# Twelve of sixteen x3 tiles turned by transposing DMAs out of memory, four tiles at a time

## The chip, the cores and the metric

The kernel runs on the eight cores of one Trainium2 chip. Each core works on one of eight batch rows and computes the whole layer for it; the cores exchange nothing. The metric is the device time of the slowest core, in microseconds, as a median over runs. TensorE (PE) multiplies, VectorE (DVE) and ScalarE (ACT) work on its results, GpSimd (POOL) and SyncE (SP) issue DMAs here. DRAM is the memory outside the core, SBUF the core's own, PSUM the banks that TensorE writes.

## The reference

For each batch row, x is 2048 tokens by 2048 features, and a token normalization stands before and after each of the two blocks:

```python
x = x + _layernorm(attn(_layernorm(x), W_q, W_kv, W_o))
x = x + _layernorm(ffn(_layernorm(x), W_fc, W_proj))

# attn: q, kv = x @ W.T per head of 128; rfft of both, each normalized to length 1,
#       cumulative sum of kv over the tokens, product, inverse fft, then @ W_o.T
# ffn:
w1 = _ternary_weight(W_fc, 64)                # 8192 x 2048, groups of 64 weights
h = jnp.square(jax.nn.relu(x @ w1.T))
hn = _rms_norm(h)
return hn @ _ternary_weight(W_proj, 64).T     # 2048 x 8192
```

## The kernel before

The kernel has three long stages, written as one program for each engine, with semaphores between them. The order on an engine is the order in which its program is written.

The first stage (to about 604 us) makes q and kv and leaves the attention's values in `vals`, 16 feature blocks by 2048 tokens in bf16, in the SBUF region `regB`.

The second stage (about 604 to 868 us) is the one that the change touches. It goes over 16 token tiles t of 128 tokens. For each tile TensorE multiplies `vals` by W_o in four column blocks o of 512 (line 486, 16 matmuls a block, 64 a tile, six PSUM banks in turn; the first eight blocks are mixed by the list `YF`). VectorE takes statistics of each block (L716), ScalarE makes the root of the variance (L958, L960), VectorE adds the residual in four pieces of 512 columns and gives x2 (L739; this is also what frees the PSUM banks), takes statistics of x2 (L746 to L756), ScalarE makes the second root (L964 to L968) and writes the normalized x3 in bf16 (L974) into one of two buffers `x3b`. The third stage needs x3 with features on the partitions, so it is turned: TensorE transposes it in 16 blocks of 128x128 (`turn_x3`, L463) into two PSUM banks, and ScalarE copies both to `x3T` (`turn_evac`, L953). `x3T` lies in the same bytes as `vals`. The turn of tile t-1 stands behind the matmuls of tile t on TensorE, and ahead of the second root of tile t on ScalarE. At t = 9, 11 and 13 the weights of the third stage's first three row blocks are prepared too: VectorE sums a block of weights (L662) and TensorE sums across partitions (L470) between column blocks 1 and 2 of that tile.

SyncE in this stage waits for the end of x2 (L739) of each tile, stores x2 to memory (`x2_scr`, L1101) and loads the residual x of tile t+2 (L1092, `xres_load`) into the buffer just used. VectorE's x2 of tile t waits for that load, for the store of x2 of tile t-2, and for x3 of tile t-2.

The third stage computes h = relu(x3 @ w1)^2 for 64 row blocks m by four groups g of 512 tokens (L505; list `FF`, which begins with (0,0), (0,1), (0,2), (1,0), (1,1), (1,2), (0,3)), with x3T of group g as the moving operand. Tile 15 is turned behind its fourth block. Then the last multiplication (L538) runs to the end. GpSimd loads the raw weights of both.

Of the kernel before, what the change touches and what calls it, by code (L numbers as in the profile page):

```python
# [9 lines left out]
BF16 = mybir.dt.bfloat16  # L10
# [4 lines left out]
P = 128  # L15
D = 2048
SEQ = 2048
T = 512
# [6 lines left out]
DMA = 16  # L25
# [55 lines left out]
def evac_count(a, act):  # L81

    return sum(on_act(job) == act for job in FILLS[:a + 1])
# [50 lines left out]
PIECE_AT = {pc: n for n, l in PIECES.items() for pc in l}  # L134


def scale_fills():


    out = []  # L140
    for t in range(NT):
        if t in PRE_AT:
            out.append(("s", PRE_AT[t]))
        if t:
            out += [("t", t - 1, 0), ("t", t - 1, 1)]
    for n in range(len(FF)):
        if n == T15_AT:
            out += [("t", 15, 0), ("t", 15, 1)]
        out += [("s", i) for i in sc_at(n)]
    for v in range(64):  # L150
        if v and rms_at(v - 1):
            out.append(("r", v - 1))
    return out


def sc_at(n):

    return [i for i in range(3, NFC) if TS[i][0] == "f" and PIECE_AT[("red", i)] + 2 == n]


def rms_at(v):
    q, t = divmod(v, 16)
    return q < 3 and t % 3 == q


RMS = [v for v in range(64) if rms_at(v)]
AUX2 = scale_fills()
AUX2_NO = {x: b for b, x in enumerate(AUX2)}


def turned(b):

    return sum(x[0] == "t" for x in AUX2[:b + 1])


def build_nc():
    nc = bass.Bass("TRN2", target_bir_lowering=False)
# [9 lines left out]
    out = nc.dram_tensor("out", [SEQ, D], F32, kind="ExternalOutput").ap()  # L187

    wo_scr = nc.dram_tensor("wo_scr", [4, P, 16, T], BF16, kind="Internal").ap()
    x2_scr = nc.dram_tensor("x2_scr", [SEQ, D], F32, kind="Internal").ap()  # L190
    h2_scr = nc.dram_tensor("h2_scr", [NT, P, NM, P], BF16, kind="Internal").ap()
    f_scr = nc.dram_tensor("f_scr", [NT, P, 3, T], F32, kind="Internal").ap()

    es = ExitStack()
    with es:
        def sem(name):
            return es.enter_context(nc.semaphore(name))
# [21 lines left out]
        s_zl, s_zr, s_zn, s_x3 = sem("x3_ln"), sem("x3_rstd"), sem("x3_nmr"), sem("x3_made")  # L219
        s_x2s = [sem(f"x2_stored{i}") for i in range(2)]  # L220
        s_a2, s_a2A = sem("aux2_filled"), sem("x3_turned")

        s_tl = [sem(f"tern_loaded{i}") for i in range(3)]
        s_tG, s_tA = sem("tern_sign"), sem("tern_abs")
# [37 lines left out]
        def mb(kb, n):  # L262
            return mf(kb, n // 2).bitcast(BF16)

        def bank(i):
            return pall[:, i * 512:(i + 1) * 512]
# [46 lines left out]
        x3b = [mb(16 + 4 * i, 2048).rearrange("p (j c) -> p j c", j=16) for i in range(2)]  # L313
        x2t = [mf(56 + 8 * i, 2048) for i in range(2)]
        x3T = vals
# [51 lines left out]
        def tensor_program(pe):  # L367
# [41 lines left out]
            def norm_q(s):  # L409
                pe.wait_ge(s_sq, s + 1)  # L410
                pe.wait_ge(s_lk, s + 1)
                pe.matmul(bank(4), blk64, sqq[:, 0, :], start=True, stop=True).then_inc(s_nq, 1)
# [44 lines left out]
            def turn_x3(t):  # L457
                pe.wait_ge(s_x3, t + 1)
                for half in range(2):
                    b = AUX2_NO[("t", t, half)]  # L460
                    aux2_free(b)
                    for k in range(8):
                        h = pe.transpose(turn_view(6 + b % 2, half)[:, k, :], x3b[t % 2][:, 8 * half + k, :], ident)  # L463
                    h.then_inc(s_a2, 1)

            def scale_sum(i):
                b = AUX2_NO[("s", i)]
                aux2_free(b)
                pe.wait_ge(s_red, i + 1)
                pe.matmul(bank(6 + b % 2)[:, 0:P], blk4, gs[i % 2][:, :], start=True, stop=True).then_inc(s_a2, 1)  # L470

            for n, (t, o) in enumerate(YF):
                if o == 0:
                    pe.wait_ge(s_val, 28 + t // 4 + 1)
                if n < 4:
                    pe.wait_ge(s_evp, 124 + n + 1)
                elif n == 4:
                    pe.wait_ge(s_lq, NS)
                elif n == 5:
                    pe.wait_ge(s_auxA, evac_count(len(FILLS) - 1, True))  # L480
                    pe.wait_ge(s_auxD, evac_count(len(FILLS) - 1, False))
                else:
                    pe.wait_ge(s_yf, Y_FREE[n - 6])
                pe.wait_ge(s_wo[o], DMA)
                for k in range(16):
                    h = pe.matmul(bank(n % 6), vals[:, k, t * P:(t + 1) * P], woq[:, o, k, :],  # L486
                                  start=(k == 0), stop=(k == 15))
                h.then_inc(s_y, 1)
                if n == 0:
                    norm_q(NS - 1)  # L490
                if o == 1 and t in PRE_AT:
                    scale_sum(PRE_AT[t])
                if o == 3 and t:
                    turn_x3(t - 1)

            for n, (m, g) in enumerate(FF):
                pe.wait_ge(s_to, TS_NO[("f", m)] + 1)
                if n < 6:
                    pe.wait_ge(s_yf, Y_FREE[58 + n])
                else:  # L500
                    pe.wait_ge(s_rl, n - 5)
                b = AUX2_NO[("t", 4 * g + 3, 1)]
                pe.wait_ge(s_a2A, turned(b))
                for k in range(16):
                    h = pe.matmul(bank((n + 4) % 6), tern[m % 3][:, k, :], x3T[:, k, g * T:(g + 1) * T],  # L505
                                  start=(k == 0), stop=(k == 15))
                h.then_inc(s_h, 1)
                if n == T15_AT:
                    turn_x3(15)
                for i in sc_at(n):  # L510
                    scale_sum(i)
# [11 lines left out]
            for v in range(64):  # L523
                q, t = divmod(v, 16)
# [314 lines left out]
        def scalar_program(se):  # L839
# [109 lines left out]
            def turn_evac(t):  # L949
                for half in range(2):  # L950
                    b = AUX2_NO[("t", t, half)]
                    se.wait_ge(s_a2, b + 1)
                    se.copy(x3T[:, 8 * half:8 * half + 8, t * P:(t + 1) * P],  # L953
                            turn_view(6 + b % 2, half)).then_inc(s_a2A, 1)

            for t in range(NT):
                se.wait_ge(s_ym, t + 1)
                se.activation(ln_y, mv_y[:, 1:2], AF.Ln, bias=eps_ln).then_inc(s_yl, 1)  # L958
                se.wait_ge(s_yl, t + 1)
                se.activation(r1[:, t:t + 1], ln_y, AF.Exp, scale=-0.5).then_inc(s_yr, 1)  # L960
                if t:
                    turn_evac(t - 1)
                se.wait_ge(s_x2n, t + 1)
                se.activation(ln_z, mv_z[:, 1:2], AF.Ln, bias=eps_ln).then_inc(s_zl, 1)  # L964
                se.wait_ge(s_zl, t + 1)
                se.activation(rs_z, ln_z, AF.Exp, scale=-0.5).then_inc(s_zr, 1)
                se.wait_ge(s_zr, t + 1)
                se.activation(nr_z, nm_z, AF.Copy, scale=rs_z).then_inc(s_zn, 1)  # L968
                se.wait_ge(s_zn, t + 1)
                if t == 0:  # L970
                    se.wait_ge(s_mm, 4 * NS)
                if t >= 2:
                    se.wait_ge(s_a2, AUX2_NO[("t", t - 2, 1)] + 1)
                se.activation(x3b[t % 2], x2t[t % 2].rearrange("p (c j) -> p j c", j=16), AF.Identity,  # L974
                              bias=nr_z, scale=rs_z).then_inc(s_x3, 1)
                if t + 1 in PRE_AT:
                    t_sign(PRE_AT[t + 1])
                    t_abs(PRE_AT[t + 1])
# [20 lines left out]
            for v in range(64):  # L999
                q, t = divmod(v, 16)  # L1000
# [61 lines left out]
        def sync_program(sp):  # L1062
# [11 lines left out]
            for u in range(16):  # L1074
                p, half = divmod(u, 2)
                for j in range(4):
                    rr, ob = divmod(j, 2)
                    o = 4 * u + j
# [8 lines left out]
            def xres_load(t):  # L1087
                if t < 2:
                    sp.wait_ge(s_mm, 4 * 28)
                else:  # L1090
                    sp.wait_ge(s_yf, 4 * (t - 1))
                sp.dma_start(out=xres[t % 2], in_=x_in[t * P:(t + 1) * P, :]).then_inc(s_xr[t % 2], DMA)  # L1092
# [6 lines left out]
            for t in range(NT):  # L1099
                sp.wait_ge(s_yf, 4 * (t + 1))  # L1100
                sp.dma_start(out=x2_scr[t * P:(t + 1) * P, :], in_=x2t[t % 2]).then_inc(s_x2s[t % 2], DMA)  # L1101
                if t + 2 < NT:
                    xres_load(t + 2)

            hT = h2_scr.rearrange("t p m c -> p t m c")

# [34 lines left out]
            for v in range(64):  # L1141
                q, t = divmod(v, 16)
# [19 lines left out]
        block.scalar(scalar_program)  # L1162
        block.gpsimd(gpsimd_program)
        block.sync(sync_program)

    return nc
# [41 lines left out]
```

## Time and profile before

| | us |
|---|---|
| median of 3 runs | 2724.26 |
| lowest, highest | 2721.40, 2725.64 |
| the profiled execution's own time | 2725.68 |
| its span on the slowest core | 2724.1 |
| spans of the eight cores | 2706.8 to 2724.1 |
| TensorE busy | 2596.1 (95%) |
| VectorE busy | 1907.0 (70%) |
| ScalarE busy | 1186.8 (44%) |

All times inside the profile are counted from the start of the span of the slowest core. The stage that the change touches is about 264 us of it; the third stage's first multiplication follows at 867.6 us and runs to about 1770 us with TensorE almost without a pause.

### The profile page before, as it was taken

The page shows a single profiled execution, that of the slowest core. Times are in us where ns is not written, and L with a number is a line of the kernel's source. Part 1 is how long each engine was busy: PE and PEld are TensorE (multiplying, and loading weights), DVE is VectorE, ACT ScalarE, POOL GpSimd, SP SyncE. Part 2 cuts the span into 40 slices and gives each one's busy share as a digit, 9 for nine tenths or more (in the row PEclk, how much of TensorE's full clock was granted, in tenths as well). Part 3 has the DMA queues.
Part 4 walks back from the last instruction along what each step waited for, and adds up shares of the span by engine and source line. Part 5 has one row for each costly group of instructions (what it writes and reads, how often), then busy time and mean ns, then how long its engine had stood idle before and what let it go on. Part 6 is the DMA issues. An engine that isn't in the chain of part 4 may idle for free.

```text
span 2724.1 us, 37274 instructions; the slowest of 8 cores (2706.8 to 2724.1 us)
## 1 busy us (share of the span) xinstructions
PE 2596.1 (95%) x12736; PEld 1215.4 (45%) x12736; DVE 1907.0 (70%) x2177; ACT 1186.8 (44%) x1309; POOL 97.3 (4%) x180
## 2 busy tenths in 40 slices
PE   5789999999989999999999999999999999997988
PEld 3344444444444444444444444444444444443433
DVE  4756666665666777777777777689998988993323
ACT  4754444433445444444444544444454444450000
POOL 0000000000000000000000000000000000000000
PEclk9999999999989999999999999999999999998999
DMA  9314444144432344444544444567677677668996
GB/s 223 121 17 79 94 97 94 27 155 147 140 124 101 70 93 79 92 79 80 98 78 91 80 84 88 100 185 223 192 195 211 195 217 210 200 182 289 307 330 240
DMA packets 133799, 388.48 MB, mean 143 GB/s; under 512 B 7792, under 2 KB 81904, under 8 KB 114672
## 3 DMA queue, kind: packets, MB, share of 16 engines
q1 hardware_dynamic: 106224, 293.82, 33.5%
q0 software_dynamic: 27392, 92.29, 20.5%
q8 instruction: 107, 1.75, 0.3%
q14 instruction: 76, 0.62, 0.1%
HBM read 390.27 MB, written 88.08 MB: 176 GB/s over the span
## 4 chain that ended last, share of the span: by engine, by line
PE 85%; DMA 6%; DVE 4%; issue 3%; ACT 2%; DVEq 0%; ACTq 0%; SPq 0%; POOLq 0%
PE pall L505 32%; PE pall L538 26%; PE pall L434 16%; PE pall L486 7%; DMA regM<-h_scr 5%; DVE gs L662 1%; DVE regM L804 1%; PE pall L393 1%; PE pall L398 1%; PE pall L470 1%; ACT regA L869 1%; PE pall L463 0%; DMA regB<-x_in 0%; PE pall L519 0%; DMA regM<-wkv 0%
## 5 line engine op out<-in xcount | busy, mean ns | idle before, releaser
L505 PE MATMUL pall<-regB,regM 128*128 128x512 bf16 x4096 | 894.3, 379 | 0.0
L505 PEld LDWEIGHTS pall<-regB,regM 128*128 128x128 bf16 x4096 | 400.7, 98 | 469.2
L434 PE MATMUL pall<-regA,regM 128*128 128x512 bf16 x2048 | 470.0, 384 | 13.9 <-ACT regA L869 13.8
L538 PE MATMUL pall<-regB,regM 128*128 128x512 bf16 x2048 | 450.7, 382 | 33.0 <-DMA regM<-h_scr 28.5
L662 DVE TENSOR_REDUCE gs<-regM 128x128 f32<-128x2048 bf16 (+1 forms) x128 | 466.0, 3640 | 0.1
L538 PE MATMUL pall<-regA,regM 128*128 128x512 bf16 x2048 | 446.5, 380 | 5.3 <-DMA regM<-h_scr 5.3
L991 ACT ACTIVATE regM<-pall 128x512 bf16<-128x512 f32 x256 | 152.6, 596 | 434.2 <-PE pall L505 431.4
L538 PEld LDWEIGHTS pall<-regB,regM 128*128 128x128 bf16 x2048 | 200.9, 99 | 280.0 <-issue 45.7
L538 PEld LDWEIGHTS pall<-regA,regM 128*128 128x128 bf16 x2048 | 200.9, 98 | 247.0 <-issue 9.1
L434 PEld LDWEIGHTS pall<-regA,regM 128*128 128x128 bf16 x2048 | 195.5, 99 | 253.6 <-issue 40.6
L941 ACT ACTIVATE regM<-regM 128x2048 bf16<-128x2048 bf16 x128 | 244.2, 1908 | 74.3 <-DVE regB L700 24.3
L771 DVE TENSOR_TENSOR regM<-regM 128x512 bf16<-128x512 bf16 x256 | 108.1, 422 | 196.2 <-ACT regM L991 196.0
L947 ACT ACTIVATE regM<-regM 128x2048 bf16<-128x2048 bf16 x128 | 243.3, 1900 | 0.0
L486 PE MATMUL pall<-regA,regB 128*128 128x512 bf16 x1024 | 232.7, 389 | 0.0
L804 DVE TENSOR_REDUCE regM<-regM 128x128 f32<-128x2048 bf16 x64 | 230.9, 3671 | 0.0
L684 DVE TENSOR_TENSOR regM<-regM,small 128x2048 bf16<-128x2048 bf16 x128 | 156.8, 1225 | 28.8 <-DVE small L680 22.7
L1012 ACT ACTIVATE regM<-regM 128x2048 bf16<-128x2048 bf16 x64 | 120.3, 1905 | 111.3 <-DVE regM L804 110.7
L486 PEld LDWEIGHTS pall<-regA,regB 128*128 128x128 bf16 x1024 | 101.9, 100 | 123.3 <-issue 11.5
L812 DVE BATCH_NORM_STATS2 regM<-pall 128x6 f32<-128x512 f32 x16 | 11.2, 698 | 160.4 <-PE pall L538 160.4
L1021 ACT COPY regM<-pall 128x512 f32<-128x512 f32 x48 | 27.8, 580 | 204.5 <-PE pall L538 202.8
L918 ACT ACTIVATE regM<-pall 128x512 bf16<-128x512 f32 x64 | 38.2, 596 | 171.5 <-PE pall L434 171.5
L1024 ACT ACTIVATE small<-small 128x1 f32<-128x1 f32 x16 | 4.7, 294 | 228.5 <-DVE small L821 228.5
(91 smaller groups left out, 1805.2 us busy)
## 6 DMA issues: line engine op xcount, KB each, us to landing
regM<-h_scr SPq DMA_DIRECT2D x63, 2048.0 KB, 10.6
regM<-wfc POOLq DMA_DIRECT2D x64, 512.0 KB, 5.4
h_scr<-regM SPq DMA_DIRECT2D x32, 1024.0 KB, 6.8
regM<-wproj POOLq DMA_DIRECT2D x64, 512.0 KB, 7.3
regB<-x_in SPq DMA_DIRECT2D x16, 1024.0 KB, 9.1
regM<-x_in SPq DMA_DIRECT2D x16, 1024.0 KB, 6.8
x_scr<-regM SPq DMA_DIRECT2D x16, 1024.0 KB, 4.7
regA<-x_scr SPq DMA_DIRECT2D x16, 1024.0 KB, 18.6
```

Source lines behind the costliest of these rows:

```text
L434: h = pe.matmul(bank(tt), wf[p % 2][:, k, tt * P:(tt + 1) * P], x1T[:, g, k, :], start=(k == 0), stop=(k == 15))
L486: h = pe.matmul(bank(n % 6), vals[:, k, t * P:(t + 1) * P], woq[:, o, k, :], start=(k == 0), stop=(k == 15))
L505: h = pe.matmul(bank((n + 4) % 6), tern[m % 3][:, k, :], x3T[:, k, g * T:(g + 1) * T], start=(k == 0), stop=(k == 15))
L538: h = pe.matmul(bank(fbank(v)), h2t[v % 2][:, m, :], wp[q % 2][:, m, :], start=(m == 0), stop=(m == NM - 1))
L662: ve.tensor_reduce(gs[i % 2][:, 0:w], traw[i % 3].rearrange("p (j n) -> p n j", n=w), axis=AX.X, op=ALU.add, apply_absolute_value=True).th ...
L684: ve.tensor_tensor(a, a, tern_bc(hf_b, i), op=ALU.is_gt).then_inc(s_tm, 1)
L771: ve.tensor_tensor(stage[i % 3][:, 4 * g:4 * g + 4, m % 2, :], r, r, op=ALU.mult).then_inc(s_h2, 1)
L804: ve.tensor_reduce(part4[r % 2][:, c, :], h4[c % 2].rearrange("p (m c) -> p c m", c=P), axis=AX.X, op=ALU.add).then_inc(s_rr, 1)
L941: se.activation(g, traw[i % 3], AF.Sign).then_inc(s_tG, 1)
L947: se.activation(a, traw[i % 3], AF.Abs).then_inc(s_tA, 1)
L991: se.activation(rt[n % 4], bank((n + 4) % 6), AF.Relu).then_inc(s_rl, 1)
L1012: se.activation(h4[c % 2], h2t[v % 2][:, 16 * c:16 * c + 16, :].rearrange("p m c -> p (m c)"), AF.Square).then_inc(s_h4, 1)
```

## The change

`NDT = 12` tiles are no longer turned by TensorE. SyncE stores the x3 of tiles 0 to 11 as rows to a new buffer in memory, `x3_scr` (512 KB a tile). When the four tiles of a token group are there, it issues 16 transposing DMAs, one for each block of 128 features, each of which reads 512 tokens x 128 features (128 KB, in pieces of 256 bytes at a pitch of 4096 bytes) and writes 128 partitions x 512 tokens into `x3T`. The third stage waits for a group's 16 DMAs where it waited for ScalarE's copies. Tiles 12 to 15 are turned as before.

```diff
@@ scale_fills
+NDT = 12
...
-        if t:
+        if t > NDT:
             out += [("t", t - 1, 0), ("t", t - 1, 1)]
@@ tensor_program
-                if o == 3 and t:
+                if o == 3 and t > NDT:
                     turn_x3(t - 1)
...
-                b = AUX2_NO[("t", 4 * g + 3, 1)]
-                pe.wait_ge(s_a2A, turned(b))
+                if g < NDT // 4:
+                    pe.wait_ge(s_xt[g], 16 * DMA)
+                else:
+                    pe.wait_ge(s_a2A, turned(AUX2_NO[("t", 4 * g + 3, 1)]))
@@ scalar_program
-                if t:
+                if t > NDT:
                     turn_evac(t - 1)
...
-                if t >= 2:
+                if 2 <= t < NDT + 2:
+                    se.wait_ge(s_x3s[t % 2], DMA * (t // 2))
+                elif t >= 2:
                     se.wait_ge(s_a2, AUX2_NO[("t", t - 2, 1)] + 1)
@@ sync_program
                 sp.dma_start(out=x2_scr[t * P:(t + 1) * P, :], in_=x2t[t % 2]).then_inc(s_x2s[t % 2], DMA)
                 if t + 2 < NT:
                     xres_load(t + 2)
+                if t < NDT:
+                    sp.wait_ge(s_x3, t + 1)
+                    sp.dma_start(out=x3_scr[t * P:(t + 1) * P, :], in_=x3b[t % 2].rearrange("p j c -> p (j c)")
+                                 ).then_inc(s_x3s[t % 2], DMA)
+                if t < NDT and t % 4 == 3:
+                    g = t // 4
+                    for i in range(2):
+                        sp.wait_ge(s_x3s[i], DMA * 2 * (g + 1))
+                    for k in range(16):
+                        sp.dma_start(out=x3T[:, k, g * T:(g + 1) * T], in_=x3_scr[g * T:(g + 1) * T, k * P:(k + 1) * P],
+                                     transpose=True).then_inc(s_xt[g], DMA)
```

TensorE's row in the second stage before, from tile 6 on (L486 are the W_o matmuls, L463 the transposes of a tile, L470 the sum across partitions):

```order
364 L486 MATMUL pall<-regA,regB 128x512 x64
365 L463 MATMUL pall<-tmat,regM 128x128 x16
366 L486 MATMUL pall<-regA,regB 128x512 x32
367 L470 MATMUL pall<-gs,tblk 128x128
368 L486 MATMUL pall<-regA,regB 128x512 x32
369 L463 MATMUL pall<-tmat,regM 128x128 x16
370 L486 MATMUL pall<-regA,regB 128x512 x64
371 L463 MATMUL pall<-tmat,regM 128x128 x16
372 L486 MATMUL pall<-regA,regB 128x512 x32
373 L470 MATMUL pall<-gs,tblk 128x128
```

TensorE's row in the same stage of the changed kernel (L492 are the W_o matmuls, L476 the sum across partitions, L469 the transposes):

```order
350 L492 MATMUL pall<-regA,regB 128x512 x592
351 L476 MATMUL pall<-gs,tblk 128x128
352 L492 MATMUL pall<-regA,regB 128x512 x128
353 L476 MATMUL pall<-gs,tblk 128x128
354 L492 MATMUL pall<-regA,regB 128x512 x128
355 L476 MATMUL pall<-gs,tblk 128x128
356 L492 MATMUL pall<-regA,regB 128x512 x32
357 L469 MATMUL pall<-tmat,regM 128x128 x16
```

Between the matmuls of tiles 1 to 12 no transposes stand any more; the first left over is that of tile 12.

SyncE's row around tile 4 before (L1101 stores x2, L1092 loads the residual of the tile after next):

```order
13 L1101 DMA x_scr<-regM 128x2048
14 L1092 DMA regM<-x_in 128x2048
15 L1101 DMA x_scr<-regM 128x2048
16 L1092 DMA regM<-x_in 128x2048
17 L1101 DMA x_scr<-regM 128x2048
```

And in the changed kernel (L1111 stores x2, L1102 loads the residual, L1116 stores x3, L1123 are the transposing DMAs):

```order
16 L1111 DMA x_scr<-regM 128x2048
17 L1102 DMA regM<-x_in 128x2048
18 L1116 DMA x_scr<-regM 128x2048
19 L1123 DMA_TRANSPOSE regB<-x_scr 128x512 x16
20 L1111 DMA x_scr<-regM 128x2048
21 L1102 DMA regM<-x_in 128x2048
22 L1116 DMA x_scr<-regM 128x2048
```

The 16 transposing DMAs of the first group stand between the x3 store of tile 3 and the x2 store of tile 4, with the residual load of tile 6 behind that. The same stands behind tiles 7 and 11.

## Rows read from the trace of the kernel before

**Rows 1.** The page's chain that ended last, shares by engine and by line.

```profile
PE 85%; DMA 6%; DVE 4%; issue 3%; ACT 2%; DVEq 0%; ACTq 0%; SPq 0%; POOLq 0%
PE pall L505 32%; PE pall L538 26%; PE pall L434 16%; PE pall L486 7%; DMA regM<-h_scr 5%; DVE gs L662 1%; DVE regM L804 1%; PE pall L393 1%; PE pall L398 1%; PE pall L470 1%; ACT regA L869 1%; PE pall L463 0%; DMA regB<-x_in 0%; PE pall L519 0%; DMA regM<-wkv 0%
```

**Rows 2.** Windows: length, busy of PE, PEld, DVE, ACT, POOL, clock, DMA share, GB/s.

```profile
650.00:690.00 40.00, 40.00 (x223) 19.59 (x221) 24.33 (x47) 16.70 (x22) 0.00 (x0) 1.00 0.38 132
770.00:810.00 40.00, 35.35 (x176) 16.60 (x175) 26.99 (x44) 19.01 (x22) 0.53 (x1) 0.91 0.45 140
```

**Rows 3.** Timeline of PE, tiles 0 to 3: start, length, line, count, idle before.

```profile
608.07 24.33 PE L486 MATMUL pall<-regA,regB 128*128 128x512 bf16 x112
635.33 1.87 PE L463 MATMUL pall<-tmat,regM 128*128 128x128 bf16 x16 [2.93 <-ACT regM L974]
637.00 14.76 PE L486 MATMUL pall<-regA,regB 128*128 128x512 bf16 x64
651.59 1.06 PE L463 MATMUL pall<-tmat,regM 128*128 128x128 bf16 x16
652.49 13.98 PE L486 MATMUL pall<-regA,regB 128*128 128x512 bf16 x64
666.30 1.06 PE L463 MATMUL pall<-tmat,regM 128*128 128x128 bf16 x16
```

**Rows 4.** Timeline of PE around tile 9, and at the stage's end.

```profile
739.83 1.06 PE L463 MATMUL pall<-tmat,regM 128*128 128x128 bf16 x16
740.73 7.07 PE L486 MATMUL pall<-regA,regB 128*128 128x512 bf16 x32
752.45 0.77 PE L470 MATMUL pall<-gs,tblk 128*128 128x128 f32 x2 [4.66 <-DVE gs L662]
753.01 9.56 PE L486 MATMUL pall<-regA,regB 128*128 128x512 bf16 x32
762.41 1.06 PE L463 MATMUL pall<-tmat,regM 128*128 128x128 bf16 x16
...
866.71 1.06 PE L463 MATMUL pall<-tmat,regM 128*128 128x128 bf16 x16
867.61 13.98 PE L505 MATMUL pall<-regB,regM 128*128 128x512 bf16 x64
```

**Rows 5.** Waits of PE from 600 to 880 us: total, times, longest.

```profile
PE pall L470 <- DVE gs L662: 14.0, 3, 4.7
```

**Rows 6.** Timeline of all engines, from the end of tile 3's matmuls.

```profile
668.69 2.73 DVE L739 SCALAR_TENSOR_TENSOR regM<-pall,small,regM 128x512 f32<-128x512 f32 x4 [0.99 <-ACT small L960]
...
671.49 0.32 SPq L1101 DMA_DIRECT2D x_scr<-regM  x1
671.90 0.38 SPq L1092 DMA_DIRECT2D regM<-x_in  x1
...
675.78 3.84 ACT L974 ACTIVATE regM<-regM,small 128x2048 bf16<-128x2048 f32 x1
```

**Rows 7.** Timeline of DVE, the x2 of tile 1.

```profile
635.63 2.73 DVE L739 SCALAR_TENSOR_TENSOR regM<-pall,small,regM 128x512 f32<-128x512 f32 x4 [1.99 <-ACT small L960]
```

**Rows 8.** DMA issues of the whole span: count, KB each, median us to landing.

```profile
regM<-h_scr SPq DMA_DIRECT2D x63, 2048.0 KB, 10.6
...
regM<-x_in SPq DMA_DIRECT2D x16, 1024.0 KB, 6.8
x_scr<-regM SPq DMA_DIRECT2D x16, 1024.0 KB, 4.7
...
wo_scr<-regM SPq DMA_DIRECT2D x64, 128.0 KB, 3.6
...
tmat<-cmat SPq DMA_DIRECT2D x1, 128.0 KB, 2.2
```

**Rows 9.** DMA queue and issues, 900 to 1700 us: packets, MB, share of 16 engines.

```profile
q1 hardware_dynamic: 59856, 30.41, 15.2%
...
h_scr<-regM SPq DMA_DIRECT2D x29, 1024.0 KB, 6.8
```

More of the change, by code:

```diff
@@ L190, in build_nc @@
     x2_scr = nc.dram_tensor("x2_scr", [SEQ, D], F32, kind="Internal").ap()
+    x3_scr = nc.dram_tensor("x3_scr", [NDT * P, D], BF16, kind="Internal").ap()
     h2_scr = nc.dram_tensor("h2_scr", [NT, P, NM, P], BF16, kind="Internal").ap()
@@ L221, in build_nc @@
         s_a2, s_a2A = sem("aux2_filled"), sem("x3_turned")
+        s_x3s = [sem(f"x3_stored{i}") for i in range(2)]
+        s_xt = [sem(f"x3_group_turned{g}") for g in range(NDT // 4)]
         s_tl = [sem(f"tern_loaded{i}") for i in range(3)]
```

## The prediction

> **What bounds the kernel now.** I read the page's chain first: 85% of what ended last is TensorE, line after line in program order, and the DMAs' 6% lies in the last stage [rows 1]. So what counts is time that TensorE works or stands still. Then I read two windows of the second stage. From 650 to 690 us TensorE is busy for all 40.00 us at full granted clock (2.4 GHz); from 770 to 810 us it is busy 35.35 and the mean clock is 0.91; the DMA engines are busy 0.38 and 0.45 of the time [rows 2]. The timeline then shows a tile: 64 matmuls, then 16 transposes. From the turn at 651.59 to the turn at 666.30 is 14.71 us [rows 3]. At tiles 9, 11 and 13 TensorE stands still three times, 14.0 us in all, for VectorE's weight sum [rows 5].
>
> **Part 1: the turns leave TensorE.** Twelve turns of 16 transposes go, those behind the matmuls of tiles 1 to 12. In a plain tile a turn holds back the next matmuls by 0.90 us (651.59 to 652.49) [rows 3]. Tile by tile:
> - Tile 1: the matmuls of tiles 0 and 1 end at 608.07+24.33 = 632.40, the turn waits 2.93 us for x3, and tile 2 starts at 637.00; its 64 matmuls take 14.76 us where the next tile's take 13.98, since part of it runs at the lower clock level (1.2 GHz) after the wait [rows 3]. Without the turn, tile 2 would start at 632.40 and end 13.81 us later (14.71-0.90). But its second block needs a bank that the first piece of tile 1's x2 frees, at 635.63+0.74 = 636.4, while TensorE is there at 632.4+3.45 = 635.85 [rows 7]: 0.5 us of waiting. Tile 2 ends at 646.7, and tile 3 starts there, not at 652.49: 5.8 us earlier, the turns of tiles 1 and 2 together.
> - Tiles 3 to 7: five turns of 0.90 = 4.5 us.
> - Tiles 8, 10 and 12: the turn stands just before the tile whose middle waits for VectorE's weight sum. At tile 9 the sum starts 12.6 us after tile 8's end (739.83 to 752.45), behind VectorE's own chain, with an idle gap of 4.66 us before it [rows 4]. VectorE starts that chain from tile 8's last matmul, which doesn't need the turn, so the gap grows from 4.66 to 5.6 us and these three turns give 0. The 32 matmuls after the gap take 9.56 against 7.07 us before it [rows 4]; a gap 0.9 us longer may cost or give some tenths there, between -0.3 and +0.3 us each. I take 0.
> - Tiles 9 and 11: 2 x 0.90 = 1.8 us.
>
> The sum is 5.8+4.5+0+1.8 = 12.1 us, and with steps rounded on the timeline 12.0: the third stage would start at 855.6 and not at 867.61 [rows 4]. TensorE has no pause behind it that would swallow a shift, and everything after is fed relative to it, so I let it pass to the end. ScalarE loses 24 copies; nothing waits for it there but at tile 1, so this counts 0.
>
> **Part 2: what SyncE and the DMA engines get.** Twelve x3 stores of 512 KB (6 MB) and three groups of 16 transposing DMAs (6 MB). At a DMA share of about 0.4 there is room for both, if a transposing DMA is anything like a plain one. The unknown is X, the time from the issue of a group's 16 DMAs to the landing of the last. No row shows a transposing DMA, so I bound it by rows:
> - from below: a plain load of the same 2048 KB lands in 10.6 us [rows 8];
> - by packets: the third stage's h store moves 512-byte packets; 59,856 packets took 15.2% of 16 engines in 800 us = 1946 us, 32.5 ns each [rows 9]. A group reads 8192 pieces of 256 bytes, 512 an engine: 512 x 32.5 ns = 16.6 us;
> - in a row: if one transposing DMA starts only when the last has landed, 16 x 2.2 = 35 us by the 128 KB load, 16 x 3.6 = 58 us by the 128 KB store [rows 8];
> - from above: the writes are 32 bytes a partition if 16 rows are turned at once, 65,536 pieces a group; at 32.5 ns each on 16 engines 133 us.
>
> I take 16.6 us, since the read side's form is known and its nearest row is a 512-byte packet, and keep 10 and 133 as ends.
>
> **What waits behind X.** All of these DMAs are SyncE's, and behind a group stand the x2 store of the tile after it and the residual load of the tile two further on. Counted from the end e of a tile's matmuls (666.30 for tile 3): x2 starts at e+2.4, the store and load are issued at e+5.2 and e+5.6, x3 is written from e+9.5 to e+13.3 [rows 6]. The x3 store lands some 3.8 us later (between 3.6 for 128 KB and 4.7 for 1024 KB [rows 8]), so a group starts at e+17.1. With the ends of Part 1 (tile 3 at 660.5, then 13.8 a tile), group 0 starts at 677.6. The load for tile 6 must have landed when TensorE needs the bank that tile 6's first x2 piece frees: tile 6 ends at 701.9, VectorE may start as late as 6.2 us behind it (6.9 us for two blocks less 0.74 for the piece), 708.1. Store and load need 7.3 us after the group. Free for X: 708.1-7.3-677.6 = 23.2 us. Groups 1 and 2 have a tile with a weight sum in the same stretch (22.6 us and not 13.8 long, 739.83 to 762.41 [rows 4]): 32 and 33 us. For the third stage itself group 2 may take 56 us. The x3 stores wait for nobody: x3b is reused two tiles later. So the time is
>
> 2724.3 - 12.0 + max(0, X-23.2) + max(0, X-32.1) + max(0, X-33.1).
>
> Up to X = 23 the DMAs cost 0; at 29 the gain is 6 us; at 33.5 it is used up. At X = 16.6 the cover left is 6.6 us.
>
> A rule of the Trainium skill bears on X. "Advanced Engine Details and Errata", section X-Bar Transpose (TRN2), has transposing DMAs as fast as regular ones, at an expected 350 to 400 GB/s. By that a group would be an estimated 5 to 6 us and the sum the same 2712.3. No row here shows it.
>
> **Rivals.**
> - *The DMAs are slow, but about as slow as the cover.* X between 29 and 36: gain and stalls balance, -6 to +8 us, about 2724. For it: SyncE's issue alone is 16 x 0.38 = 6 us [rows 6] even for plain DMAs, and eight cores do the same together. Against it: the packet price already comes from eight cores at once.
> - *Turned one after another (slower).* If transposing DMAs don't overlap each other, a group takes 16 landings. At 3.6 us each, X = 57.6: stalls of 34.4+25.5+24.5 = 84.4 us, less 12.0: 2796.7. Its place is VectorE's L739 at tiles 6, 10 and 14, waiting for the residual; it decides from 2.1 us a DMA on. For it: small DMAs in this trace land in 2.2 to 3.6 us. Against it: plain DMAs overlap, 2 MB of them in 10.6 us [rows 8]. Half-overlapped, X is 36 to 52, and the time 2732 to 2780. Beside it stands "VectorE: DVE Perf Modes", section The three transpose paths, of the Trainium skill: 1309 ns for a 128x128 by DMA against 390 ns on TensorE, and its rules send a transpose to TensorE where PSUM will do. With 64 squares in a row that is an estimated 84 us a group and 2876 in all. For TensorE the trace differs: 16 squares hold it for 0.90 us, 56 ns each.
> - *Writes in 32-byte pieces (slower).* X = 133: 2724.3-12.0+109.8+100.9+99.9 = 3023.
> - *The change gives less than its turns.* If the idle time only moves to another wait on tiles 2 to 8 (VectorE is busy 24.33 of 40 us [rows 2], so it has room), the gain is as low as 5 us. Small; it goes with the first rival.
>
> **How the numbers follow.** The forecast (X under 29): 0.58, at 2712.3, its own range 2708 to 2718. About even (X 29 to 36, or a gain lost elsewhere): 0.12. Half-overlapped, to 2780: 0.12. In a row, 2797 and above: 0.13. 32-byte pieces: 0.05. The range leaves the last two out, 0.18, and runs from 2708 (turns absorbed at tiles 8, 10 and 12 pay after all, 2.7 us, with spread of the runs) to 2780. Faster by more than 0.2% (5.4 us, about what a measurement here can tell from no change): 0.58; within: 0.12; slower: 0.12+0.13+0.05 = 0.30. The sum was made on one execution of 2725.68 us with a span of 2724.1; the median of the runs, 2724.26, is within 1.5 us of it, so I take the difference from the median.
>
> **What the changed profile would show.** The 16 transposing DMAs should be issued within about 10 us and land within 23. If Part 1 is right, the third stage's first matmul starts near 855.6 us, tiles 3 to 8 are 13.8 us apart, the wait at tile 1 for x3 is gone, and the three waits for VectorE's weight sum grow from 4.7 to 5.6 us. I am wrong if L739 waits for a DMA at tiles 6, 10 or 14, if SyncE's queue shows long transposing issues, or if TensorE's first third-stage matmul waits for a group.

## The result

The changed kernel takes 2711.76 us (median of 4 runs, 2711.14 to 2712.97), the kernel before 2724.12 us in the same comparison. The ratio is 0.9954, with a 95% interval of 0.9939 to 0.9968: 12.4 us faster. The profiled execution has a span of 2711.4 us on its slowest core, where it was 2724.1. In some later runs one die's cores had a lower granted clock and took some per cent longer; every ratio and every median below leaves those runs out.

The saving is made inside the second stage. I measure the stage from the second of its own matmul stretches (608.07 us before [rows 3]) to the first matmul of the third stage (867.61 [rows 4]): 259.5 us before. TensorE's timeline of the changed kernel, same core (L492 are the W_o matmuls, L476 the sum across partitions, L469 the transposes that are left, L513 the third stage):

```profile
607.57 27.79 PE L492 MATMUL pall<-regA,regB 128*128 128x512 bf16 x128
636.17 72.68 PE L492 MATMUL pall<-regA,regB 128*128 128x512 bf16 x336 [0.82 <-DVE regM L747]
710.61 27.79 PE L492 MATMUL pall<-regA,regB 128*128 128x512 bf16 x128 [1.75 <-DVE regM L747]
743.96 0.77 PE L476 MATMUL pall<-gs,tblk 128*128 128x128 f32 x2 [5.57 <-DVE gs L670]
744.52 29.15 PE L492 MATMUL pall<-regA,regB 128*128 128x512 bf16 x128
779.24 0.77 PE L476 MATMUL pall<-gs,tblk 128*128 128x128 f32 x2 [5.57 <-DVE gs L670]
779.80 30.27 PE L492 MATMUL pall<-regA,regB 128*128 128x512 bf16 x128
815.64 0.77 PE L476 MATMUL pall<-gs,tblk 128*128 128x128 f32 x2 [5.57 <-DVE gs L670]
816.20 8.43 PE L492 MATMUL pall<-regA,regB 128*128 128x512 bf16 x32
824.47 1.06 PE L469 MATMUL pall<-tmat,regM 128*128 128x128 bf16 x16
...
854.78 13.98 PE L513 MATMUL pall<-regB,regM 128*128 128x512 bf16 x64
```

The stage is 854.78-607.57 = 247.2 us long, 12.3 less, and nothing behind it gives that back. The 2.93 us wait for x3 at tile 1 [rows 3] is gone. A wait of 0.82 us for x2 (L747 is L739 before) has come in its place, one of 1.75 us stands at 710.61, and each of the three gaps for VectorE's weight sum, 4.66 us before [rows 4], is 5.57 us. TensorE's waits from 600 to 880 us sum it up; before, the first line was 14.0 us [rows 5]:

```profile
PE pall L476 <- DVE gs L670: 16.7, 3, 5.6
PE pall L492 <- DVE regM L747: 2.6, 2, 1.8
```

What SyncE did (start, length of the issue, line; L1123 are the transposing DMAs, L1111 the x2 store, L1102 the residual load, L1116 the x3 store):

```profile
674.07 0.34 SPq L1116 DMA_DIRECT2D x_scr<-regM  x1
677.35 21.54 SPq L1123 DMA_TRANSPOSE regB<-x_scr  x16
699.00 0.50 SPq L1111 DMA_DIRECT2D x_scr<-regM  x1
699.59 0.38 SPq L1102 DMA_DIRECT2D regM<-x_in  x1
...
735.31 21.11 SPq L1123 DMA_TRANSPOSE regB<-x_scr  x16
...
805.38 22.53 SPq L1123 DMA_TRANSPOSE regB<-x_scr  x16
```

And the view of line L1123 by itself, with the time from issue to landing of one such DMA:

```profile
L1123 SPq DMA_TRANSPOSE regB<-x_scr x48: 1107/1231/2245, 677.4 to 825.7; - x48
...
DMA to landing us min/median/max: 2.6/2.9/8.0
```

A transposing DMA of 128 KB holds SyncE's queue for 1.231 us as a median, where a plain DMA takes 0.32 to 0.38 us [rows 6]. Group 0 takes 21.5 us to issue. Its last DMA, by itself in the same view:

```profile
L1123 SPq DMA_TRANSPOSE regB<-x_scr x1: 1474/1474/1474, 697.4 to 697.4; - x1
...
DMA to landing us min/median/max: 5.6/5.6/5.6
```

It lands at 697.4+5.6 = 703.0, so X, counted from 677.35, is 25.6 us here. The residual of tile 6, issued at 699.59, lands 9.8 us later, and VectorE's x2 of tile 6 waits for it (timeline of VectorE):

```profile
709.60 2.73 DVE L747 SCALAR_TENSOR_TENSOR regM<-pall,small,regM 128x512 f32<-128x512 f32 x4 [6.41 <-DMA regM<-x_in]
```

That is TensorE's 1.75 us at 710.61. On this core it is the only place where a DMA of the change is waited for. On two of the eight cores a second wait stands behind group 1, at tile 10; on core 1 it costs TensorE 2.2 us, as a gap for the weight sum of 7.80 and not 5.57 us:

```profile
770.20 2.73 DVE L747 SCALAR_TENSOR_TENSOR regM<-pall,small,regM 128x512 f32<-128x512 f32 x4 [3.25 <-DMA regM<-x_in]
780.42 0.76 PE L476 MATMUL pall<-gs,tblk 128*128 128x128 f32 x2 [7.80 <-DVE gs L670]
```

### The profile page after: what moved, and what is told of

Its sections match the earlier page's. It is cut to its first block, busy times and chain, and to the rows that moved or that the text cites. A ratio compares the mean times of both kernels' runs of the same rounds, so it can differ in the third digit from the quotient of the medians.

```text
span 2711.4 us, 36884 instructions; the slowest of 8 cores (2688.6 to 2711.4 us)
## 1 busy us (share of the span) xinstructions
PE 2583.7 (95%) x12544; PEld 1204.4 (44%) x12544; DVE 1906.9 (70%) x2177; ACT 1164.8 (43%) x1285; POOL 97.5 (4%) x180
## 4 chain that ended last, share of the span: by engine, by line
PE 76%; DMA 8%; DVE 8%; issue 4%; ACT 3%; SPq 1%; DVEq 0%; ACTq 0%; POOLq 0%
PE pall L513 32%; PE pall L546 20%; PE pall L440 16%; DMA regM<-h_scr 7%; PE pall L492 5%; DVE regM L812 3%; DVE gs L670 2%; PE pall L399 1%; PE pall L404 1%; SPq L1123 1%; PE pall L476 1%; ACT regM L1022 1%; ACT regA L877 1%; DMA regB<-x_in 0%; DVE small L754 0%
## 5 line engine op out<-in xcount | busy, mean ns | idle before, releaser
L513 PE MATMUL pall<-regB,regM 128*128 128x512 bf16 x4096 | 894.3, 379 | 0.0
L513 PEld LDWEIGHTS pall<-regB,regM 128*128 128x128 bf16 x4096 | 400.7, 98 | 469.2
L440 PE MATMUL pall<-regA,regM 128*128 128x512 bf16 x2048 | 470.7, 385 | 13.9 <-ACT regA L877 13.8
L949 ACT ACTIVATE regM<-regM 128x2048 bf16<-128x2048 bf16 x128 | 244.2, 1908 | 75.9 <-DVE regB L708 25.7
L492 PE MATMUL pall<-regA,regB 128*128 128x512 bf16 x1024 | 227.7, 385 | 2.6 <-DVE regM L747 2.6
L492 PEld LDWEIGHTS pall<-regA,regB 128*128 128x128 bf16 x1024 | 101.4, 99 | 126.6 <-issue 10.6
```

Of the source, the lines that this page charges most:

```text
L440: h = pe.matmul(bank(tt), wf[p % 2][:, k, tt * P:(tt + 1) * P], x1T[:, g, k, :], start=(k == 0), stop=(k == 15))
L949: se.activation(g, traw[i % 3], AF.Sign).then_inc(s_tG, 1)
```

## The experiments

All times are compared with the kernel before on the same chip, as a ratio with its 95% interval; the chip is not the same for all runs, so the ratios are what to compare, and not the medians. The stage's length, taken from the profile of each core as above, is a finer measure: it was 257.7 to 259.6 us on the eight cores before (mean 259.3) and 247.0 to 249.5 after (mean 247.5).

### What the turns are worth when the DMAs cost nothing

```diff
@@ sync_program: the x3 stores and the transposing DMAs of tiles 0 to 11 are left out
-                if t < NDT: ... (store of x3)
-                if t < NDT and t % 4 == 3: ... (16 transposing DMAs)
@@ tensor_program, scalar_program: and the waits for them
```

> Leaves out the turning of tiles 0 to 11 by anything: no transposes on TensorE, no x3 stores, no transposing DMAs; x3T of these tiles keeps the attention's values, so what the third stage multiplies is not x3. It measures what the turns' removal is worth if the DMAs cost nothing. My theory (the changed kernel has one stall of 1.75 us at tile 6's residual, and nothing else of the DMAs is on the path): 1.75 us less than the changed kernel, 2710.0 us, no wait of VectorE's L747 for a DMA, the third stage's first matmul at about 853 us. Rival (the DMAs' traffic slows other loads and stores here and later, the turns themselves were worth more than 14 us): 2706 us or less.

Ratio 0.9949 (0.9929 to 0.9968). The stage is 246.0 us as a mean, 13.3 less than before and 1.6 less than in the change. TensorE's waits of the slowest core:

```profile
PE pall L476 <- DVE gs L668: 16.7, 3, 5.6
...
PE pall L492 <- DVE regM L745: 0.8, 1, 0.8
```

So the removal is worth 13.3 us and the DMAs cost 1.6 us of it on a mean core. The 2706 us of the rival are not reached. In total time the two kernels can't be told apart; the stage tells them apart on all cores (245.1 to 246.3 us here, 247.0 to 249.5 in the change; 0.8 us of waiting for x2 here, 1.4 to 2.9 there).

### Plain DMAs of the same size

```diff
-                        sp.dma_start(out=x3T[:, k, g * T:(g + 1) * T], in_=x3_scr[g * T:(g + 1) * T, k * P:(k + 1) * P],
-                                     transpose=True).then_inc(s_xt[g], DMA)
+                        r0 = g * T + P * (k // 4)
+                        sp.dma_start(out=x3T[:, k, g * T:(g + 1) * T],
+                                     in_=x3_scr[r0:r0 + P, (k % 4) * T:(k % 4 + 1) * T]).then_inc(s_xt[g], DMA)
```

> The x3 stores stay; in place of each of the 48 transposing DMAs stands a plain one of the same 128 KB from the same buffer to the same place (pieces of 1 KB), so x3T holds other data than x3 turned. My theory (what is dear is the transposing form, which holds SyncE's queue 1.35 us a DMA): a plain one holds it 0.32 to 0.38 us, a group is issued in about 6 us, lands within 12, the stall at tile 6 is gone, 2710.0 us. Rival (the stall comes from the 12 MB that are added, whatever their form): the load for tile 6 is late again, 2711.8 us as in the changed kernel.

Ratio 0.9950 (0.9933 to 0.9968); the stage is 246.1 us. The line's own view:

```profile
L1124 SPq DMA_DIRECT2D regB<-x_scr x48: 319/432/442, 676.9 to 809.9; - x48
...
DMA to landing us min/median/max: 2.2/4.7/6.6
```

The same bytes, to the same place, at the same point in SyncE's order, hold it 0.43 us each and not 1.23, and the stall is gone on all cores. So it isn't the 12 MB. The two forms differ in their pieces too, 128 of 1 KB here and 512 of 256 bytes there; the next run has 128 pieces of 256 bytes and costs what 512 do, so the number of pieces is out as well. What is left is the transposing form itself; plain DMAs with pieces of 256 bytes were not run.

### Smaller and larger transposing DMAs

One tile at a time, 192 DMAs of 32 KB:

```diff
+                if 1 <= t <= NDT:
+                    u = t - 1
+                    sp.wait_ge(s_x3s[u % 2], DMA * (u // 2 + 1))
+                    for k in range(16):
+                        sp.dma_start(out=x3T[:, k, u * P:(u + 1) * P], in_=x3_scr[u * P:(u + 1) * P, k * P:(k + 1) * P],
+                                     transpose=True).then_inc(s_xt[u // 4], DMA)
```

> The same squares turned by DMA, but one tile at a time: 16 transposing DMAs of 128 tokens x 128 features (32 KB) behind the residual load of the next tile, 192 in all and not 48. It tells how SyncE's 1.35 us for a 512x128 DMA is made up. If it is a fixed price of each transposing DMA: 16 x 1.35 = 21.6 us a tile, longer than a tile's 13.8 us, so some 7 us of stall on each of ten tiles, about 2780 us. If it is in proportion to the rows read (my theory, since 512 rows took 1.23 us as a median): about 0.35 to 0.5 us each, 5.5 to 8 us a tile, hidden between the tiles, no stall, 2710 us.

Ratio 1.0284 (1.0259 to 1.0308), the slowest core's span 2797.9 us, the stage 321.7 us as a mean. My theory fell here. The view of the line, and the waits of TensorE and VectorE from 600 to 960 us:

```profile
L1118 SPq DMA_TRANSPOSE regB<-x_scr x192: 1093/1233/2696, 640.1 to 932.3; - x192
```

```profile
PE pall L476 <- DVE gs L670: 47.6, 3, 17.6
PE pall L492 <- DVE regM L747: 28.5, 6, 8.5
```

```profile
DVE regM L747 <- DMA regM<-x_in: 83.8, 8, 13.2
```

A DMA of 128 rows holds SyncE as long as one of 512 rows: 1.233 us against 1.231. The price is per DMA. The sixteen of a tile then take some 21 us in a stage that moves on every 13.8 us, and VectorE waits for the residual in eight tiles: late residuals at L747 that no longer hide behind TensorE's banks.

The other way, tiles 0 to 7 as one group, with 256 KB a DMA:

```diff
-                if t < NDT and t % 4 == 3:
+                if t in (7, 11):
                     g = t // 4
+                    lo = 0 if t == 7 else 2 * T
...
-                        sp.dma_start(out=x3T[:, k, g * T:(g + 1) * T], in_=x3_scr[g * T:(g + 1) * T, k * P:(k + 1) * P],
+                        sp.dma_start(out=x3T[:, k, lo:(g + 1) * T], in_=x3_scr[lo:(g + 1) * T, k * P:(k + 1) * P],
```

> The changed kernel with tiles 0 to 7 turned as one group of eight by 16 transposing DMAs of 1024 tokens x 128 features (256 KB each), behind tile 7, and tiles 8 to 11 as before. It doubles one size. If SyncE is held for a fixed 1.23 us by each transposing DMA, as 32 KB and 128 KB ones have shown alike, the group is issued in 20 to 22 us, there is no group behind tile 3, and so no stall at tile 6: 2710 us. If above some size the price grows with the rows, 2.5 us each and 40 us for the group: residual of tile 10 about 11 us late, 2721 us.

Ratio 0.9995 (0.9976 to 1.0014); the stage is 247.3 to 254.3 us (mean 250.3). By the stage this is still 9.0 us shorter than before, which the ratio doesn't show; I leave that open. SyncE's timeline:

```profile
729.96 29.32 SPq L1124 DMA_TRANSPOSE regB<-x_scr  x16
...
806.43 21.69 SPq L1124 DMA_TRANSPOSE regB<-x_scr  x16
```

Neither expectation holds: the group takes 29.3 us, 25.7 to 34.1 over the cores, and not 20 to 22 or 40. The mean of 1.83 us (29.32/16) is no price of 1024 rows, though. The view of the line for the first ten DMAs, and then for the tenth to the thirteenth:

```profile
L1124 SPq DMA_TRANSPOSE regB<-x_scr x10: 1252/1298/1916, 730.0 to 742.6; - x10
```

```profile
L1124 SPq DMA_TRANSPOSE regB<-x_scr x4: 1916/2464/4559, 742.6 to 749.6; - x4
...
DMA to landing us min/median/max: 5.8/8.1/10.0
```

The first ten hold SyncE 1.298 us as a median, hardly more than DMAs of 512 rows. The longest come where the DMA engines are full: the time of their packets is 1.10 of theirs from 744 to 754 us, where it is 0.48 beside the second half of group 0 in the change (687 to 699 us):

```profile
744.00:754.00 10.00, 9.95 (x44) 4.46 (x44) 4.71 (x9) 0.81 (x3) 0.53 (x1) 0.94 1.10 140
```

```profile
687.00:699.00 12.00, 12.00 (x58) 5.37 (x56) 8.24 (x16) 3.32 (x7) 0.00 (x0) 1.00 0.48 90
```

The columns are those of [rows 2]. A plain store behind the group is held longer as well (1.29 us at 761.51, where 0.32 is usual). That SyncE waits there for the engines to keep up is my reading; no run separates it from the number of rows.

The place of the cost is another too. VectorE waits 4.82 us for the residual of tile 10, where 1.0 is usual, and TensorE's longest wait is no longer for x2 but for the weight sum behind it:

```profile
769.85 2.73 DVE L747 SCALAR_TENSOR_TENSOR regM<-pall,small,regM 128x512 f32<-128x512 f32 x4 [4.82 <-DMA regM<-x_in]
780.08 0.77 PE L476 MATMUL pall<-gs,tblk 128*128 128x128 f32 x2 [9.38 <-DVE gs L670]
```

9.38 us in place of 5.55: x2 is 3.8 us late and TensorE loses 3.8. At tile 10 a late x2 costs at once, since the next tile's middle waits for VectorE; the 3.8 us that my sum allowed there before TensorE needs a bank (6.2 less 2.4) don't exist at that tile. Core 1 of the change shows the same with the smaller group.

### The same DMAs, issued in three portions

```diff
+                if t >= 4 and (t - 4) // 4 < NDT // 4 and t % 4 < 3:
+                    g = t // 4 - 1
+                    if t % 4 == 0:
+                        for i in range(2):
+                            sp.wait_ge(s_x3s[i], DMA * 2 * (g + 1))
+                    for k in ((0, 6), (6, 11), (11, 16))[t % 4:t % 4 + 1]:
+                        for kk in range(*k):
+                            ... (the transposing DMA of block kk), placed behind xres_load(t + 2)
```

> The 48 DMAs of the change unaltered, but a group's 16 are issued 6, 5 and 5 behind the residual loads of the three tiles after it, and not all in a row before the next tile's x2 store. My theory (the only cost of the DMAs is that the store and load of the next tile stand 21.5 us behind them in SyncE's order): L747 waits for no DMA, 2710.0 us, 1.8 less than the changed kernel, which is near what a comparison can tell; TensorE's 1.75 us wait for L747 is gone from the trace. Rival (the queue on the DMA engines, not the order of issue, delays the load): a wait remains, 2711.8 us or above, spread over several tiles.

Ratio 0.9947 (0.9926 to 0.9968); the stage is 245.1 to 246.6 us (mean 246.0), the same as with no DMAs at all. VectorE waits for no DMA, and TensorE's 1.75 us is gone:

```profile
PE pall L492 <- DVE regM L747: 0.8, 1, 0.8
```

The whole cost of the DMAs in the change is thus that a group stands in one piece ahead of the next tile's store and load. The total time can't show 1.6 us; the pair `after_mv` and `spread_mv` below shows the same step where it is worth more.

### All sixteen tiles

```diff
-NDT = 12
+NDT = 16
```

(with the last turn of TensorE and ScalarE taken out, and VectorE waiting for the x3 stores before it reuses their bytes)

> All sixteen tiles turned by transposing DMAs, the last group too, whose DMAs have no matmuls of the second stage to hide behind. It tests the formula for the cover. My theory: tile 15's x3 is stored 17.1 us after its matmuls, a group takes 21.5+2.9 = 24.4 us, so group 3 is there at +41.5 us; TensorE needs it for its seventh block, at +20.7; it stands still about 21 us, of which four turns of 0.9 us come back, and the lower clock after the wait costs about 1.5: 2711.8+21-3.6+1.5 = 2731 us. Rival (a group's time is not on the path even here, since the stage can run on): 2708 us.

Ratio 1.0008 (0.9989 to 1.0027), median 2728.63 us against 2731 expected. TensorE waits for the last group:

```profile
893.15 13.32 PE L513 MATMUL pall<-regB,regM 128*128 128x512 bf16 x48 [13.32 <-DMA regB<-x_scr]
```

Tile 15's matmuls end at 853.43 and the group is there at 893.15, +39.7 us (I had 41.5). The wait is 13.3 us and not 21, since TensorE had lost time in that stretch already to a weight sum (3.3 us) and to the lower clock behind it. With no matmuls to hide behind, the group's time is on the path, and the whole gain of the change is lost. This is why four tiles stay on TensorE.

### The three turns that the gap swallowed

The first try moved TensorE's sum across partitions to behind block 3 of its tile and VectorE's work on it behind that tile's x2:

```diff
-                if o == 1 and t in PRE_AT:
+                if o == 3 and t in PRE_AT:
                     scale_sum(PRE_AT[t])
```

> The kernel before, with TensorE's sum across partitions at tiles 9, 11 and 13 moved from behind column block 1 to behind block 3, and VectorE's work on it behind that tile's x2. It takes away the gap behind which three turns were hidden. If the three gaps of 4.66 us and the low clock after them (2.6 us each) go: 2724.1-21.9 = 2702 us. Rival (VectorE becomes late at these tiles, 17.1 us of work in a tile of 14.7): part of it comes back as waits for L739, 2712 us.

> The changed kernel with the same move. If the turns of tiles 8, 10 and 12 were worth nothing because of the gap, they are now worth 0.9 us each, but groups 1 and 2 lose the longer tile that covered them and stall as group 0 does (3 x 1.75 us): 5.5+4.5+1.8+2.7-5.3 = 9.2 us faster than the same kernel without the change, 2693 us if that is at 2702. Rival (the change is worth 12.4 us whatever stands around it): 2690 us; and L747 waits for a DMA at tile 6 alone.

> The same move with the transposing DMAs issued 6, 5 and 5 behind the next three tiles' residual loads. If the stalls come from SyncE's order: no wait of L747 for a DMA, 14.5 us faster than the kernel before with the same move, 2688 us if that is at 2702. Rival (the DMA engines are what is late): no better than with the group issued in a row, 2693 us.

The first gave 1.0032 (1.0019 to 1.0045), slower and not 22 us faster. The sum and the turn take PSUM banks 6 and 7 in turn, and the second half of the turn now waits for the bank that VectorE frees only behind x2:

```profile
760.71 1.01 PE L463 MATMUL pall<-tmat,regM 128*128 128x128 bf16 x8 [8.54 <-DVE small L674]
```

The second gave 0.9954 (0.9936 to 0.9971), with VectorE waiting for the residual at two tiles, not one or three; the third 0.9915 (0.9899 to 0.9931), a mean stage of 236.5 against 245.4 us of the second. Both have one bank wait of 9.9 us left at tile 13, so between these two only the order in which SyncE issues the 48 DMAs differs. The order is worth 8.9 us of stage here, and the total time shows it too. The waits of VectorE and TensorE in the second:

```profile
DVE regM L745 <- DMA regM<-x_in: 16.9, 2, 10.2
```

```profile
PE pall L492 <- DVE regM L745: 10.0, 3, 7.2
```

In the third, VectorE waits for no DMA. With the gap at tile 9 gone the stage moves faster, and the same group 1 that cost seven cores nothing, or next to nothing, in the change now costs TensorE up to 7.2 us: the small 1.6 us of the change depend on the weight sum's gaps. The comparison with the first says nothing on the turns, as its wait is an artefact of my move.

The second try puts TensorE's sum behind block 0 of the next tile; VectorE's part stands behind x2 as in the first:

```diff
-        if t in PRE_AT:
-            out.append(("s", PRE_AT[t]))
+        if t - 1 in PRE_AT:
+            out.append(("s", PRE_AT[t - 1]))
...
-                if o == 1 and t in PRE_AT:
-                    scale_sum(PRE_AT[t])
+                if o == 0 and t - 1 in PRE_AT:
+                    scale_sum(PRE_AT[t - 1])
```

> The kernel before, with TensorE's sum across partitions for tiles 9, 11 and 13 moved to behind the first column block of the next tile, so that it shares no PSUM bank in turn with the transposes before it (the first try of the move had put a wait of 8.5 us for that bank in the gap's place), and VectorE's work on it behind the x2 of its own tile. The three gaps of 4.66 us and the low clock after them (2.6 us each) should go: 2724-21.9 = 2702 us, the stage 237.6 us long and not 259.5. Rival (VectorE's 17.1 us of work in such a tile stalls TensorE elsewhere): 2710 us or more.

> The same move in the kernel with twelve tiles turned by DMA, a group's DMAs issued 6, 5 and 5 behind the next three tiles' residual loads. Theory (the turns of tiles 8, 10 and 12 gave nothing in the change only because the gap for VectorE stood behind them): without the gap all twelve count, 14.5 us less than the kernel before with the same move, 2688 us, the stage about 223 us. Rival (they are worth nothing anyway, or VectorE is the next bound): 11 to 12 us less, 2690 to 2691 us, with new waits of TensorE for L745.

In the kernel before it gives 0.9912 (0.9898 to 0.9927): the stage is 236.3 us, 23.0 less, and no gap for L662 is left. With the DMAs in portions it gives 0.9888 (0.9872 to 0.9905), median 2691.78 us, the lowest time of all versions here; the stage is 226.7 us. The difference in the stage is 9.6 us and not 14.5. Its timeline:

```profile
634.83 110.67 PE L492 MATMUL pall<-regA,regB 128*128 128x512 bf16 x512 [0.82 <-DVE regM L745]
745.33 0.38 PE L476 MATMUL pall<-gs,tblk 128*128 128x128 f32 x2
745.55 27.79 PE L492 MATMUL pall<-regA,regB 128*128 128x512 bf16 x128
773.18 0.39 PE L476 MATMUL pall<-gs,tblk 128*128 128x128 f32 x2
773.40 24.34 PE L492 MATMUL pall<-regA,regB 128*128 128x512 bf16 x112
800.82 1.86 PE L469 MATMUL pall<-tmat,regM 128*128 128x128 bf16 x16 [3.08 <-ACT regM L983]
802.48 4.33 PE L492 MATMUL pall<-regA,regB 128*128 128x512 bf16 x16
```

From tile 2 to tile 12 TensorE now runs without a pause, so the turns of tiles 8, 10 and 12 count in full. What takes 4.6 us back is the first turn that is left, of tile 12: it waits 3.08 us for an x3 that is late behind VectorE's weight work, then runs at the lower clock level (1.86 us for what takes 1.06) and so do the matmuls after it (4.33 us for 3.62). 9.6+3.1+0.8+0.7 = 14.2. In total time the two versions are about 6.5 us apart by their ratios, not 9.6; what lies outside the stage differs by up to 5 us between single profiles, and I leave that open.

## Why the prediction held, and where it did not

**Part 1, the turns.** The waits came and went where I had them, tile by tile. Tile 1's wait went and a small one for x2 came (0.82 us where I had 0.5). The plain tiles are 13.8 us apart. The gaps for the weight sum grew by 0.9 us each, 16.7 against 14.0 us, so three turns gave nothing; the version without gaps shows that they do count when nothing stands behind them. One term was mis-sized: for the matmuls after the gaps I took 0, "between -0.3 and +0.3 us each". Before, 32 of them took 9.56 us against 7.07 at the higher clock level [rows 4]; in the changed kernel the three stretches take 1.36, 2.48 and 1.36 us more than at full clock (29.15 and 30.27 less 27.79, 8.43 less 7.07), against 2.5, 2.6 and 2.7 before: 2.6 us less on this core, 1.8 us less in the version without DMAs. It belongs to the result, 13.3 us for the removal where I had 12.0. What such a stretch loses lies between 1.4 and 2.5 us after gaps of the same 5.57 us, so the longer wait alone doesn't explain it, and why the lower level ends earlier in some is not settled.

**Part 2, the size of X.** This step failed: "I take 16.6 us", from the price of a packet on the DMA engines. X was 25.6 on this core, 23.1 at the least. What sets it is SyncE, which each transposing DMA holds for 1.23 us (21.5 us for 16), whether it moves 32 or 128 KB. My only bound for the issue was a plain DMA's 0.38 us, and the issue stood in the text as a remark on a rival, not as a term. The bounds of 10 and 133 us held it. The profile was to show 16 DMAs "issued within about 10 us"; it showed 21.5. Of the three signs by which I was to be wrong two showed: VectorE's x2 waits for a DMA at tile 6, and SyncE's queue shows long transposing issues. The third, TensorE waiting for a group, did not.

**What waits behind X.** This step was wrong in kind. The formula lets the store and load follow the landing of the group, X. SyncE waits only for its own queue: it issues the store at 699.00, at once behind the last transposing DMA and 4 us before that one lands. Then the load took 9.8 us and not the usual 6.8 [rows 8]. The two errors nearly cancel: with the X of this core the formula gives a stall of 2.4 us, and 1.75 was measured. But the stall doesn't follow X from core to core: core 3, with an X of 23.1 us, waits 2.07 us, and core 7, with 25.8, 1.73. "The cover left is 6.6 us" was therefore wrong too: there was none. For group 1 the edge of 32.1 us was too high, as a late x2 at tile 10 lengthens the gap for the weight sum at once: core 1 lost 2.2 us there with an issue of 22.95 us.

**The sum.** That 12.0 us came out as 12.4 is in part luck. Two errors of opposite sign met: the removal was worth 1.3 us more on a mean core, the DMAs cost 1.6 us more, and the stage became 11.7 us shorter. The forecast case was X under 29 us, and that was met with 25.6, 3.4 us from its edge.

**The rivals.** None happened as written. *Turned one after another* was wrong in its mechanism (each lands in 2.9 us, and the next is issued some 1.3 us behind it, so they overlap) and right in its form: they are issued one after another, at 1.23 and not 3.6 us. With 64 DMAs for a group and not 16 it did come about, 2.8% slower. 32-byte pieces would have shown as 133 us and are out. As to the pages of the Trainium skill: a group at the rate of "Advanced Engine Details and Errata", section X-Bar Transpose (TRN2), would take an estimated 5 to 6 us, and the trace disagrees: 2 MB in 21.5 us is 97 GB/s. The Trainium skill's 1309 ns for a 128x128, in "VectorE: DVE Perf Modes", section The three transpose paths, is near the 1233 ns that one such DMA holds SyncE here. But four such squares in one DMA cost the same, so 64 in a row were never the case here.

## What to carry to other kernels

Before work moves from an engine to a DMA queue, ask what the issue of each such DMA holds the queue for, and which transfers stand behind it: here SyncE's order, not the bytes, decided. Issue a block of dear DMAs in portions behind the transfers that the next tiles need (1.6 us in this kernel, 8.9 us once the weight sum's gaps were gone), and make each one large (128 KB cost what 32 KB did). And a time saved just ahead of a wait for another engine is not saved; in this stage moving that wait was worth 23 us, nearly twice the change.

## What the runs showed that I had not expected

A transposing DMA held SyncE 1.23 us at 128 rows of 128 and at 512 rows of 128, and 1.30 us as a median over the first ten of 1024 rows, before the DMA engines were full; in the same place a plain one of 128 KB held it 0.43 us. At 16 in a row, slow ones included, that is a rate of 25, 97 and 143 GB/s. When issued in portions beside the store and load of a tile, a single one took longer (1.57 us as a median, 7.3 us to landing, on the core with the longest span) and still cost nothing.
